# Who adds the last six batches: one share add moved to GpSimd, one matmul group moved to VectorE

## The chip, the core and the metric

One core of a Trainium2 chip runs the whole program. The metric is device time in microseconds (us) of one execution; the median of three runs of the kernel before is 844.27 us (842.95 to 844.43). TensorE is called PE (its weight loads PEld), VectorE DVE, ScalarE ACT, GpSimd POOL, and the queue that issues the transfers SP.

## The reference, cut to what matters

```python
def reference(x, adj, L0_gnn_bias, L0_gnn_gumbel):      # x: (64, 128, 1024) float32
    h = jnp.maximum(_layernorm(x, axis=-1), 0.0)
    x = x + _L0_gnn_ref(h, adj, L0_gnn_bias, L0_gnn_gumbel)
    return x

# in _L0_gnn_ref(x, weight, bias, gumbel)
    xp = jnp.transpose(x, (2, 0, 1))
    x_avg = xs.mean(axis=1)                              # mean of h over the 64 batches
    x_norm = x_avg / jnp.maximum(jnp.linalg.norm(x_avg, axis=-1, keepdims=True), 1e-12)
    sim = (x_norm @ x_norm.T + 1.0) * 0.5
    ...                                                  # a graph from sim and gumbel, its weights Wn
    xw = jnp.einsum('nbt,to->nbo', xp, weight)
    out = jnp.einsum('sd,sbt->dbt', Wn, xw) + bias
```

The graph can only be made once the mean of `h` over all 64 batches is there. The change is in the last stretch of that mean.

## The kernel before

**Stage one: the sum of h.** The 64 batches (each 128 partitions x 1024 columns, float32) stream through a ring `x1` of four slots of four batches: 16 groups, numbered g = 0 to 15, batch q = 0 to 3 in each. For each group DVE takes the moments (`statistics`), POOL, with one reciprocal from DVE, makes scale and shift by a Newton step (`moments`, `normalise`), and ACT turns each batch into h in place (`h1`, L534, counted by `h1_ready`). The sum over the batches is made in two places. PE adds three batches of a group into PSUM by matmuls with the identity (`sum_rest`, `sum_element`, L1118; a float32 matmul of 512 columns is two records, so a batch is four). POOL adds the fourth into the SBUF tile `share` (`sum_last`, L476, counted by `share_summed`). Group g lies in slot g % 4.

**The end of the sum.** The last two groups, 14 (slot 2) and 15 (slot 3), are dealt out otherwise. Scale and shift of group 15 are made on DVE, by five small instructions in a chain (L792 to L801, each 128x4, from L792's `newton_a` to L801's shift, which gives `affine_ready` its last count); POOL only makes `neg_mean` and `var_half` for them (L453, L455). PE adds batches 1, 2, 3 of group 14 and batches 0, 1 of group 15. DVE adds batch 0 of group 14 (L804), normalises batches 2 and 3 of group 15 (L807, without the maximum) and adds them with the maximum (L812). Then DVE adds PSUM and `share` into `total`, in two halves of the columns, both behind one semaphore `sum_done` (L815 to L817).

**What follows.** ACT squares each half (L561), PE sums the squares (L1154, eight matmuls for each half), and a chain of short steps on all engines leads to the similarity matmuls (L1182), their comparison with the noise on DVE (L850), the masks (L856, with POOL's L512) and the weights. In PE's queue six of the eight column blocks of the projection of one kept batch (L1135) stand between the sum and L1154. POOL makes the noise (L494, eight pieces) behind a wait on the last `share_summed`, then `h_lo` of two batches (L504), for which ACT makes `h` and `h_hi` (L579, L583) ahead of its copies `adj_t` (L632). SP loads the Gumbel numbers over the ring's slots as they come free (L387): pieces 6 and 7 go where batches 0, 1 and 2, 3 of group 14 were, and the loads of x for stage two (L389) stand behind them in SP's queue. Stage two, from about 172 us to the end, is a loop over pairs of batches in which PE (L1252) has nearly no gap.

The order of work on each engine is written out by hand. Nothing below is moved by a scheduler.

Of the kernel before, what the change touches and what calls it, by code (L numbers as in the profile page):

```python
# [5 lines left out]
ALU = mybir.AluOpType  # L6
# [44 lines left out]
def gnn_program(nc, x, weight, bias, gumbel, out):  # L51
    B, T, N = x.shape
    P = 128
    S = N // P
    H = N // 2
    G = 4
    RING = 4
    STEPS = B // G // RING
# [16 lines left out]
    with ExitStack() as ctx:  # L75
# [22 lines left out]
        ident = keep("ident", [P, P])  # L98
# [53 lines left out]
        x1 = place(r, "x1", [P, RING, G, N], F32)  # L152
# [16 lines left out]
        q = region(22 * ROW)  # L169
        share = place(q, "share", [P, N], F32)  # L170
# [19 lines left out]
        ps = ctx.enter_context(nc.psum_tensor("ps", [P, 4, N], F32))  # L190
        SUM, NORMS, ROWS, FEATS, Y = 0, 1, 2, 3, 3
        HALVES = (slice(0, H), slice(H, N))
# [41 lines left out]
        h1_ready = sem("h1_ready")  # L234
        pair_summed = [sem(f"pair_summed{pair}") for pair in range(2)]
        h_last = sem("h_last")
        share_summed = sem("share_summed")
        sum_done = sem("sum_done")
# [115 lines left out]
        def _(sp):  # L354
# [25 lines left out]
            for c in range(S):  # L380
                if c >= 2:

                    done = B // G - RING + (c - 2) // 2 + 1
                    sp.wait_ge(pair_summed[c % 2], done)
                    if c % 2 == (0 if c // 2 == RING - 1 else 1):
                        sp.wait_ge(share_summed, done)
                sp.dma_start(gumbel_of(c), gumbel_rows[:, c]).then_inc(pairs_in[c], 16)  # L387
            def load(b, slot):
# [35 lines left out]
        def _(pool):  # L424
# [20 lines left out]
            def moments(j, k):  # L445

                g = j * RING + k
                mean, var = (mean_var[:, k % 2, :, n] for n in range(2))
                pool.wait_ge(mean_var_ready, (g + 1) * G)
                pool.tensor_tensor(var_eps[:], var, c_eps[:], ALU.add).then_inc(var_eps_ready, 1)  # L450
                if not isinstance(g, int) or g:
                    pool.wait_ge(affine_ready, g)
                pool.tensor_tensor(neg_mean[:], mean, c_neg[:], ALU.mult).then_inc(newton_step, 1)  # L453
                pool.wait_ge(var_eps_ready, g + 1)
                pool.tensor_tensor(var_half[:], var_eps[:], c_half[:], ALU.mult).then_inc(newton_step, 1)  # L455
# [30 lines left out]
            for k in range(RING - 1):  # L486
                normalise(STEPS - 1, k, group_kept(k))
                sum_last((STEPS - 1) * RING + (k - 1), (k - 1) % RING)
            moments(STEPS - 1, RING - 1)

            def make_noise(c):

# [1 line left out]
                pool.tensor_tensor(noise[:, c], gumbel_of(c)[:, :, 1], gumbel_of(c)[:, :, 0],  # L494
                                   ALU.subtract).then_inc(noise_ready, 1)

            pool.wait_ge(share_summed, B // G + 1)
            for c in range(S):
                make_noise(c)

# [225 lines left out]
        def _(dve):  # L726
# [72 lines left out]
            dve.tensor_tensor(scale, newton_c[:], inv0[:], ALU.mult).then_inc(last_step, 1)  # L799
            dve.wait_ge(last_step, 4)  # L800
            dve.tensor_tensor(shift, neg_mean[:], scale, ALU.mult).then_inc(affine_ready, 1)  # L801
            dve.wait_ge(h1_ready, B - 2 * G + 1)
            dve.wait_ge(share_summed, B // G - 2)
            dve.tensor_tensor(share[:], share[:], x1[:, RING - 2, 0], ALU.add).then_inc(share_summed, 1)  # L804
            dve.wait_ge(affine_ready, B // G)
            for q in (2, 3):
                dve.tensor_scalar(x1[:, RING - 1, q], x1[:, RING - 1, q], scale[:, q:q + 1], shift[:, q:q + 1],  # L807
                                  ALU.mult, ALU.add).then_inc(h_last, 1)
            for n, q in enumerate((2, 3)):
                dve.wait_ge(h_last, n + 1)  # L810
                dve.wait_ge(share_summed, B // G - 1 + n)
                dve.scalar_tensor_tensor(out=share[:], in0=x1[:, RING - 1, q], scalar=0.0, in1=share[:],  # L812
                                         op0=ALU.max, op1=ALU.add).then_inc(share_summed, 1)
            dve.wait_ge(share_summed, B // G + 1)
            dve.wait_ge(sum_done, 1)  # L815
            for half in HALVES:
                dve.tensor_tensor(total[:, half], ps[:, SUM, half], share[:, half], ALU.add).then_inc(total_ready, 1)  # L817


# [282 lines left out]
        def _(pe):  # L1102
# [10 lines left out]
            turn(w_in[:])  # L1113
            pe.wait_ge(w_cols_ready, 1)
            turn(w_cols[:])
            def sum_element(k, q, stop=False):
                for half in range(2):
                    mm = pe.matmul(ps[:, SUM, half * H:half * H + H], ident[:],  # L1118
                                   x1[:, k, q, half * H:half * H + H], start=False, stop=stop)
                return mm  # L1120

            def sum_rest(j, k, first=0):
                for q in range(first, first + G - 1):
                    pe.wait_ge(h1_ready, (j * RING + k) * G + q + 1)
                    mm = sum_element(k, q)
                    if q == 1 or q == first + G - 2:
                        mm.then_inc(pair_summed[q // 2], 1)

            with pe.Fori(0, STEPS - 1) as j:
# [7 lines left out]
                if S - 1 in nodes:  # L1137
                    mm.then_inc(y_done, 1)

            for k in range(RING - 1):  # L1140
                sum_rest(STEPS - 1, k, first=1 if k == RING - 2 else 0)

            pe.wait_ge(h1_ready, B - G + 1)
            sum_element(RING - 1, 0)
            pe.wait_ge(h1_ready, B - G + 2)
            sum_element(RING - 1, 1, stop=True).then_inc(sum_done, 1)
            pe.wait_ge(w_full_ready, 1)
            project_kept(0, range(0, 6))

# [1 line left out]
            for s in range(S):  # L1151
                if s % KS == 0:
                    pe.wait_ge(avg_sq_ready, s // KS + 1)
                mm = pe.matmul(ps[0:S, NORMS, 0:P], chunk_cols[:, s], avg_sq[:, s * P:s * P + P],  # L1154
                               start=(s == 0), stop=(s == S - 1))
# [186 lines left out]
```

## Time and profile before

| | |
|---|---|
| median of 3 runs | 844.27 us |
| the profiled execution | 848.61 us, span 846.70 us |
| PE busy | 816.7 us, 96% of the span |
| DVE, ACT, POOL busy | 699.6, 444.6, 244.3 us |
| mean granted TensorE clock | 0.981 |
| last chain, by engine | PE 82%, issue 10%, DVE 5% |

The table is read like this: over the whole span PE is the bound, but the stretch that the change touches lies between 94 and 105 us, where four engines hand work to each other. Whatever that stretch gains or loses is passed on through a chain of dependent steps to the loop, and from there to the end. Times in the rows are counted from the start of the span.

### The profile page before, as it was taken

The numbers are of one execution on the slowest core, as the hardware profiler recorded it, in microseconds if no ns is written. First come the engines' busy times: TensorE is split into PE (matmuls) and PEld (weight loads), VectorE is DVE, ScalarE is ACT, GpSimd is POOL, SyncE is SP. The second block draws the span as 40 slices with busy tenths as digits, with TensorE's granted clock in tenths as the row PEclk, the third lists the DMA queues.
The fourth block names the chain that finished last, engine by engine and source line by source line (L and its number), as shares of the span: only waits on it lengthen the run. The fifth ranks groups of instructions, "written<-read, shape, count | busy, mean of one in ns | idle before, by whom it ended". The sixth has DMA issues, their size and how long they took to land.

```text
span 846.7 us, 14063 instructions
## 1 busy us (share of the span) xinstructions
PE 816.7 (96%) x4694; PEld 420.1 (50%) x4694; DVE 699.6 (83%) x1006; ACT 444.6 (53%) x590; POOL 244.3 (29%) x234
## 2 busy tenths in 40 slices
PE   3999999888999999999999999999999999999997
PEld 1444474434555555555555555555555555555553
DVE  6999867988888888888888888888888888888884
ACT  3889757954444444444444444444444444444440
POOL 3777571002222222222222222222222222222220
PEclk7999989989999999999999999999999999999999
DMA  8999940002222222222222222222222222222212
GB/s 352 342 402 415 423 203 1 0 26 101 100 100 101 100 101 101 100 100 101 100 100 101 100 100 101 100 101 101 100 100 101 100 101 101 100 100 100 100 50 99
DMA packets 28954, 110.52 MB, mean 131 GB/s; under 512 B 2904, under 2 KB 3040, under 8 KB 27872
## 3 DMA queue, kind: packets, MB, share of 16 engines
q1 hardware_dynamic: 28896, 109.66, 34.8%
q8 instruction: 47, 0.77, 0.4%
q14 instruction: 11, 0.09, 0.0%
HBM read 76.09 MB, written 33.56 MB: 129 GB/s over the span
## 4 chain that ended last, share of the span: by engine, by line
PE 82%; issue 10%; DVE 5%; ACT 1%; DMA 1%; POOL 1%; DVEq 0%; POOLq 0%; ACTq 0%; SPq 0%
PE ps L1252 65%; PE ps L1118 4%; PE ps L1232 3%; PE ps L1234 3%; PE ps L1233 3%; DVE halves L775 2%; PE ps L1182 1%; DVE halves L769 1%; DMA x<-in_x_dram 1%; ACT x L534 1%; PE ps L1110 0%; POOL h_lo L504 0%; ACT adj_t L632 0%; DVE result L1024 0%; DVE adj L850 0%
## 5 line engine op out<-in xcount | busy, mean ns | idle before, releaser
L1252 PE MATMUL ps<-right,left 128*128 128x512 f16 x2688 | 593.8, 380 | 5.1 <-ACT left L606 2.5
L1252 PEld LDWEIGHTS ps<-right,left 128*128 128x128 f16 x2688 | 260.3, 98 | 311.7 <-ACT left L606 4.4
L504 POOL TENSOR_TENSOR h_lo<-h,h_hi 128x1024 f16<-128x1024 f32 x62 | 165.6, 2672 | 520.1 <-ACT h_hi L583 520.1
L606 ACT CAST left<-z 128x512 f16<-128x512 f32 x217 | 125.7, 616 | 189.8 <-DVE z L979 109.1
L999 DVE TENSOR_TENSOR left<-z,left 128x512 f16<-128x512 f32 x217 | 143.4, 684 | 21.6 <-ACT left L606 21.6
L1024 DVE SCALAR_TENSOR_TENSOR result<-result,bias_sb,x 128x1024 f32<-128x1024 f32 (+1 forms) x65 | 138.0, 2124 | 0.1
L579 ACT ACTIVATE h<-x,norms 128x1024 f32<-128x1024 f32 x62 | 76.8, 1239 | 95.1 <-POOL h_lo L504 94.3
L1118 PE MATMUL ps<-x,ident 128*128 128x512 f32 x188 | 85.1, 613 | 10.7 <-ACT x L534 10.7
L1232 PE MATMUL ps<-w_hi,h_hi 128*128 128x128 f16 x496 | 87.5, 221 | 2.2 <-DVE degree L921 2.0
L1234 PE MATMUL ps<-w_hi,h_lo 128*128 128x128 f16 x496 | 87.6, 221 | 0.0
L1233 PE MATMUL ps<-w_lo,h_hi 128*128 128x128 f16 x496 | 87.6, 221 | 0.0
L966 DVE TENSOR_TENSOR z<-ps,dinv_y 128x1024 f32<-128x1024 f32 x62 | 75.5, 1217 | 0.0
L1006 DVE TENSOR_TENSOR ps<-u,ps 128x512 f32<-128x512 f32 x32 | 22.3, 696 | 61.8 <-ACT u L618 61.8
L534 ACT ACTIVATE x<-x,norms 128x1024 f32<-128x1024 f32 x62 | 72.1, 1230 | 2.3 <-POOL norms L471 2.3
L1014 DVE TENSOR_TENSOR result<-ps,dinv_row 128x512 f32<-128x512 f32 x96 | 65.6, 683 | 2.6 <-PE ps L1252 2.6
L583 ACT CAST h_hi<-h 128x1024 f16<-128x1024 f32 x62 | 64.8, 1046 | 2.0
L1118 PEld LDWEIGHTS ps<-x,ident 128*128 128x128 f32 x188 | 35.9, 195 | 59.3 <-issue 39.2
L1232 PEld LDWEIGHTS ps<-w_hi,h_hi 128*128 128x128 f16 x496 | 48.9, 99 | 10.8 <-DVE degree L921 2.2
L1233 PEld LDWEIGHTS ps<-w_lo,h_hi 128*128 128x128 f16 x496 | 48.9, 99 | 7.1
L1234 PEld LDWEIGHTS ps<-w_hi,h_lo 128*128 128x128 f16 x496 | 49.0, 99 | 0.0
L624 ACT COPY u<-ps 128x512 f32<-128x512 f32 x32 | 18.8, 586 | 50.6 <-PE ps L1252 50.6
L769 DVE BATCH_NORM_STATS2 halves<-x 128x6 f32<-128x512 f32 x64 | 42.0, 656 | 1.5 <-DMA x<-in_x_dram 1.1
(146 smaller groups left out, 558.6 us busy)
## 6 DMA issues: line engine op xcount, KB each, us to landing
x<-in_x_dram SPq DMA_DIRECT2D x66, 512.0 KB, 3.9
out_dram<-result SPq DMA_DIRECT2D x63, 512.0 KB, 2.8
x<-in_x_dram SPq DMA_DIRECT2D x31, 1024.0 KB, 7.1
x<-in_L_gnn_gumbel_dram SPq DMA_DIRECT2D x6, 1024.0 KB, 10.5
pairs<-in_L_gnn_gumbel_dram SPq DMA_DIRECT2D x2, 1024.0 KB, 8.6
dinv_row<-dinv_dram SPq DMA_DIRECT2D x1, 512.0 KB, 3.8
out_dram<-result SPq DMA_DIRECT2D x2, 256.0 KB, 2.5
w_in<-in_adj_dram SPq DMA_DIRECT2D x1, 64.0 KB, 1.9
```

The costliest lines, as they stand in the source:

```text
L504: pool.tensor_tensor(h_lo[:, parity], h[:], h_hi[:, parity], ALU.subtract).then_inc(h_lo_ready, 1)
L534: act.activation(x1[:, k, q], x1[:, k, q], ACT.Relu, scale=scale, bias=shift).then_inc(h1_ready, 1)
L579: act.activation(h[:], x2[slot][:], ACT.Relu, scale=scale, bias=shift).then_inc(h_ready, 1)
L606: act.copy(left[:, parity, k, 0], z[:, of]).then_inc(left_hi_ready, 1)
L966: dve.tensor_tensor(of.rearrange("p e (c n) -> p e c n", n=P), y_bank(e).rearrange("p (e c n) -> p e c n", c=KS, n=P), dinv_rows.rearrange ...
L999: dve.tensor_tensor(left[:, parity, k, 1], z[:, LEFT[k]], left[:, parity, k, 0], ALU.subtract).then_inc(left_lo_ready, 1)
L1024: dve.scalar_tensor_tensor(out=result[:, e, cols_], in0=result[:, e, cols_], scalar=bias_sb[:, 0:1], in1=x2[slot][:, cols_], op0=ALU.add, ...
L1118: mm = pe.matmul(ps[:, SUM, half * H:half * H + H], ident[:], x1[:, k, q, half * H:half * H + H], start=False, stop=stop)
L1232: pe.matmul(out_, h_hi[:, e, node], w_hi[:], start=True, stop=False)
L1233: pe.matmul(out_, h_hi[:, e, node], w_lo[:], start=False, stop=False)
L1234: mm = pe.matmul(out_, h_lo[:, e, node], w_hi[:], start=False, stop=True)
L1252: mm = pe.matmul(bank(BANK[k]), left[:, parity, k, left_part, i * P:i * P + P], right[:, right_half, i, RIGHT[k]], start=(k in OPENS and n ...
```

## The change

It moves three things. POOL adds batch 0 of group 14, right behind its `var_half` for group 15, where DVE added it before. DVE adds batch 3 of group 14, behind its two normalisations, where PE added it before. The semaphore `sum_done` counts the two halves of the PSUM sum apart, and each half of `total` waits only for its own. The waits of SP before Gumbel pieces 6 and 7 and of POOL before the noise follow the new counts of `share_summed` (18 instead of 17 at the end).

```diff
@@ sync
                     sp.wait_ge(pair_summed[c % 2], done)
-                    if c % 2 == (0 if c // 2 == RING - 1 else 1):
+                    if c // 2 == RING - 1:
+                        sp.wait_ge(share_summed, done + c % 2)
+                    elif c % 2:
                         sp.wait_ge(share_summed, done)
@@ gpsimd
             moments(STEPS - 1, RING - 1)
+            pool.wait_ge(h1_ready, B - 2 * G + 1)
+            pool.tensor_tensor(share[:], share[:], x1[:, RING - 2, 0], ALU.add).then_inc(share_summed, 1)
...
-            pool.wait_ge(share_summed, B // G + 1)
+            pool.wait_ge(share_summed, B // G + 2)
@@ vector
-            dve.wait_ge(h1_ready, B - 2 * G + 1)
-            dve.wait_ge(share_summed, B // G - 2)
-            dve.tensor_tensor(share[:], share[:], x1[:, RING - 2, 0], ALU.add).then_inc(share_summed, 1)
             dve.wait_ge(affine_ready, B // G)
             for q in (2, 3):
                 dve.tensor_scalar(x1[:, RING - 1, q], x1[:, RING - 1, q], scale[:, q:q + 1], shift[:, q:q + 1],
                                   ALU.mult, ALU.add).then_inc(h_last, 1)
+            dve.wait_ge(h1_ready, B - G)
+            dve.wait_ge(share_summed, B // G - 1)
+            dve.tensor_tensor(share[:], share[:], x1[:, RING - 2, G - 1], ALU.add).then_inc(share_summed, 1)
             for n, q in enumerate((2, 3)):
                 dve.wait_ge(h_last, n + 1)
-                dve.wait_ge(share_summed, B // G - 1 + n)
+                dve.wait_ge(share_summed, B // G + n)
...
-            dve.wait_ge(share_summed, B // G + 1)
-            dve.wait_ge(sum_done, 1)
-            for half in HALVES:
+            dve.wait_ge(share_summed, B // G + 2)
+            for n, half in enumerate(HALVES):
+                dve.wait_ge(sum_done, n + 1)
                 dve.tensor_tensor(total[:, half], ps[:, SUM, half], share[:, half], ALU.add).then_inc(total_ready, 1)
@@ tensor
-            for k in range(RING - 1):
-                sum_rest(STEPS - 1, k, first=1 if k == RING - 2 else 0)
+            for k in range(RING - 2):
+                sum_rest(STEPS - 1, k)
+            sum_rest(STEPS - 1, RING - 2, elements=(1, 2))
...
             pe.wait_ge(h1_ready, B - G + 2)
-            sum_element(RING - 1, 1, stop=True).then_inc(sum_done, 1)
+            for half in range(2):
+                sum_half(RING - 1, 1, half, stop=True).then_inc(sum_done, 1)
```

On POOL the place is the end of stage one (`x_101` is the ring `x1`). Before, the noise follows the small instructions of group 15:

```order
L453 TENSOR_TENSOR neg_mean<-mean_var,c_neg 128x4 [waits affine_ready]
L455 TENSOR_TENSOR var_half<-var_eps,c_half 128x4 [waits var_eps_ready]
L494 TENSOR_TENSOR noise<-pairs 128x1024 [waits pairs_in0,share_summed]
L494 TENSOR_TENSOR noise<-pairs 128x1024 [waits pairs_in1]
L494 TENSOR_TENSOR noise<-x_101 128x1024 [waits pairs_in2]
```

With the change the same place on POOL (its lines are two higher up to `moments`, four higher behind it):

```order
L455 TENSOR_TENSOR neg_mean<-mean_var,c_neg 128x4 [waits affine_ready]
L457 TENSOR_TENSOR var_half<-var_eps,c_half 128x4 [waits var_eps_ready]
L493 TENSOR_TENSOR share<-share,x_101 128x1024 [waits h1_ready]
L498 TENSOR_TENSOR noise<-pairs 128x1024 [waits pairs_in0,share_summed]
L498 TENSOR_TENSOR noise<-pairs 128x1024 [waits pairs_in1]
```

The share add now stands between `var_half` and the noise.

On DVE the place is from the Newton chain of group 15 to `total`; `inv_76` is the tile `inv0`, `x_101` the ring `x1`. Before:

```order
L792 TENSOR_TENSOR newton_a<-inv_76 128x4 [waits inv0_ready]
L795 TENSOR_TENSOR newton_b<-newton_a,var_half 128x4 [waits newton_step,last_step]
L797 TENSOR_TENSOR newton_c<-c_three,newton_b 128x4 [waits last_step]
L799 TENSOR_TENSOR norms<-newton_c,inv_76 128x4 [waits last_step]
L801 TENSOR_TENSOR norms<-neg_mean,norms 128x4 [waits last_step]
L804 TENSOR_TENSOR share<-share,x_101 128x1024 [waits share_summed,h1_ready]
L807 TENSOR_SCALAR x_101<-x_101,norms 128x1024 [waits affine_ready]
L807 TENSOR_SCALAR x_101<-x_101,norms 128x1024
L812 SCALAR_TENSOR_TENSOR share<-x_101,share 128x1024 [waits share_summed,h_last] x2
L817 TENSOR_TENSOR total<-ps,share 128x512 [waits sum_done,share_summed]
L817 TENSOR_TENSOR total<-ps,share 128x512
```

With the change, behind the same Newton chain:

```order
L805 TENSOR_TENSOR norms<-neg_mean,norms 128x4 [waits last_step]
L808 TENSOR_SCALAR x_101<-x_101,norms 128x1024 [waits affine_ready]
L808 TENSOR_SCALAR x_101<-x_101,norms 128x1024
L812 TENSOR_TENSOR share<-share,x_101 128x1024 [waits share_summed,h1_ready]
L816 SCALAR_TENSOR_TENSOR share<-x_101,share 128x1024 [waits share_summed,h_last] x2
L821 TENSOR_TENSOR total<-ps,share 128x512 [waits sum_done,share_summed]
L821 TENSOR_TENSOR total<-ps,share 128x512 [waits sum_done]
```

DVE still has one plain add, but of another batch and behind the two normalisations, and the second half of `total` has a wait of its own. On PE four records of L1118 (one batch) are gone ahead of L1135, and nothing else stands elsewhere.

## Rows read from the trace of the kernel before

**Rows 1.** The chain that ended last, in order of time (start, length, engine and tile), 94 to 106 us.
```profile
94.64 9.01 PE ps L1118 x20
...
103.75 0.70 DVE total L817
...
105.25 1.91 PE ps L1154 x16
```
**Rows 2.** Timeline, DVE, 95 to 102 us: start, length, line, operation, tiles.
```profile
95.57 0.16 DVE L792 TENSOR_TENSOR newton_a<-inv 128x4 f32<-128x4 f32 x1
...
96.35 0.16 DVE L801 TENSOR_TENSOR norms<-neg_mean,norms 128x4 f32<-128x4 f32 x1
96.43 1.22 DVE L804 TENSOR_TENSOR share<-share,x 128x1024 f32<-128x1024 f32 x1
97.58 0.81 DVE L807 TENSOR_SCALAR x<-x,norms 128x1024 f32<-128x1024 f32 x1
...
99.02 1.22 DVE L812 SCALAR_TENSOR_TENSOR share<-x,share 128x1024 f32<-128x1024 f32 x1
100.34 1.23 DVE L812 SCALAR_TENSOR_TENSOR share<-x,share 128x1024 f32<-128x1024 f32 x1
```
**Rows 3.** Timeline, ACT, the two batches of group 15.
```profile
97.49 2.36 ACT L534 ACTIVATE x<-x,norms 128x1024 f32<-128x1024 f32 x2
```
**Rows 4.** Timeline, PE, 96 to 105 us.
```profile
96.51 7.13 PE L1118 MATMUL ps<-x,ident 128*128 128x512 f32 x16
103.48 1.50 PE L1135 MATMUL ps<-w_full,x 128*128 128x128 f32 x12
```
**Rows 5.** Timeline, POOL, 92 to 103 us (in brackets the idle time before).
```profile
92.40 2.37 POOL L476 TENSOR_TENSOR share<-share,x 128x1024 f32<-128x1024 f32 x1 [0.73 <-ACT x L534]
...
95.03 0.20 POOL L453 TENSOR_TENSOR neg_mean<-mean_var,c_neg 128x4 f32<-128x4 f32 x1
95.19 0.20 POOL L455 TENSOR_TENSOR var_half<-var_eps,c_half 128x4 f32<-128x4 f32 x1
101.65 1.90 POOL L494 TENSOR_TENSOR noise<-pairs 128x1024 f32<-128x1024 f32 x1 [6.26 <-DVE share L812]
```
**Rows 6.** Timeline, stage two, POOL and DVE, 302 to 310 us.
```profile
305.59 3.25 POOL L504 TENSOR_TENSOR h_lo<-h,h_hi 128x1024 f16<-128x1024 f32 x1 [12.82 <-ACT h_hi L583]
302.57 1.27 DVE L1024 SCALAR_TENSOR_TENSOR result<-result,bias_sb,x 128x1024 f32<-128x1024 f32 x1
...
306.77 3.15 DVE L1024 SCALAR_TENSOR_TENSOR result<-result,bias_sb,x 128x1024 f32<-128x1024 f32 x1
```
**Rows 7.** Timeline, the masks, POOL and DVE, 126 to 133 us.
```profile
131.99 0.29 POOL L512 TENSOR_SCALAR_AFFINE_SELECT nmask<-nmask 128x128 bf16<-128x128 bf16 x1 [0.96 <-DVE nmask L856]
126.20 0.68 DVE L856 TENSOR_TENSOR nmask<-adj,adj_t 128x1024 bf16<-128x1024 bf16 x1
...
132.07 0.76 DVE L856 TENSOR_TENSOR nmask<-adj,adj_t 128x1024 bf16<-128x1024 bf16 x1 [0.22 <-ACT adj_t L632]
```
**Rows 8.** Transfers by kind: count, size of one, median us to landing.
```profile
x<-in_L_gnn_gumbel_dram SPq DMA_DIRECT2D x6, 1024.0 KB, 10.5
```
**Rows 9.** Timeline, ACT and DVE, 118 to 126 us.
```profile
118.73 1.24 ACT L579 ACTIVATE h<-x,norms 128x1024 f32<-128x1024 f32 x1 [2.48 <-POOL h_lo L504]
...
122.87 1.01 ACT L632 CAST adj_t<-ps 128x1024 bf16<-128x1024 f32 x1 [1.81 <-PE ps L1176]
124.77 1.01 ACT L632 CAST adj_t<-ps 128x1024 bf16<-128x1024 f32 x1 [0.89 <-PE ps L1176]
119.03 4.13 DVE L850 TENSOR_TENSOR adj<-ps,noise 128x512 bf16<-128x512 f32 x6 [0.40 <-PE ps L1182]
```
**Rows 10.** Stretches: length, PE busy, granted clock share, DMA share, GB/s.
```profile
91.20:94.70 3.50, 2.53 (x7) 1.00 1.00 421
...
163.00:166.30 3.30, 1.32 (x22) 1.00 0.00 0
166.30:170.00 3.70, 2.92 (x23) 0.51 0.00 0
```

More of the change, by code:

```diff
@@ L1115, in _, with sum_half, sum_rest @@
             turn(w_cols[:])
[L1116 to L1123, printed above, removed]
+            def sum_half(k, q, half, stop=False):
+                return pe.matmul(ps[:, SUM, half * H:half * H + H], ident[:], x1[:, k, q, half * H:half * H + H],
+                                 start=False, stop=stop)
+            def sum_rest(j, k, elements=range(G - 1)):
+                for q in elements:
                     pe.wait_ge(h1_ready, (j * RING + k) * G + q + 1)
-                    mm = sum_element(k, q)
-                    if q == 1 or q == first + G - 2:
+                    sum_half(k, q, 0)
+                    mm = sum_half(k, q, 1)
+                    if q in (1, 2):
                         mm.then_inc(pair_summed[q // 2], 1)
@@ L1138, in project_kept @@
                     mm.then_inc(y_done, 1)
-            for k in range(RING - 1):
-                sum_rest(STEPS - 1, k, first=1 if k == RING - 2 else 0)
+            for k in range(RING - 2):
+                sum_rest(STEPS - 1, k)
+            sum_rest(STEPS - 1, RING - 2, elements=(1, 2))
             pe.wait_ge(h1_ready, B - G + 1)
-            sum_element(RING - 1, 0)
+            for half in range(2):
+                sum_half(RING - 1, 0, half)
             pe.wait_ge(h1_ready, B - G + 2)
-            sum_element(RING - 1, 1, stop=True).then_inc(sum_done, 1)
+            for half in range(2):
+                sum_half(RING - 1, 1, half, stop=True).then_inc(sum_done, 1)
             pe.wait_ge(w_full_ready, 1)
```

## The prediction

> **What bounds the kernel now.** PE is busy for nearly the whole span, but the change lies in a stretch where four engines wait for each other, so I read the chain that ended last there, and then each engine's timeline beside it. In the chain the reader is to see PE's twenty records of the identity sum (five batches of four), then at once the first half of `total` on DVE at 103.75, and 1.50 us behind it PE's sum of squares at 105.25 [rows 1]. From there the chain is a row of short steps that each wait for the one before, down to the loop of stage two, so what L1154 gains or loses goes to the end of the kernel. DVE was done with its last share add at 100.34 + 1.23 = 101.57 [rows 2] and then waited some 2.2 us for PE. PE's sum is the bound of this place, by 2.2 us and no more: the next one is DVE's own chain.
>
> **The change on PE.** One batch of five goes: four records. Sixteen records take 7.13 us from the first start to the last end [rows 4], at 0.43 us from start to start, so four are 1.72 us and eight take 7.13 - 8 x 0.43 = 3.69 us. PE would then not be fed without a gap: batch 2 of group 14 lasts from 96.51 to about 98.5, and group 15's batches come from ACT at 97.49 + 1.23 = 98.72 and, 1.13 later, 99.85 [rows 3, 4]. With a release of 0.05 the eight records run from 98.77 to 102.46, and the first half, two records earlier, is done at 101.60. Nothing new binds so far: the sum would be 1.2 us earlier for the second half, 2.0 for the first.
>
> **The change on DVE, if nothing holds it.** The share add of 1.22 us leaves its place behind L801 and comes back behind the two normalisations. The normalisation waits only for L801 and would start one step of the chain behind it: the four steps from 95.57 to 96.35 are 0.20 each, so 96.55. The two take 99.02 - 97.58 = 1.44, so the add starts at 97.99, and its own wait (batch 3 of group 14, ready one ACT step before 98.72, at 97.59) is over. It now waits on nothing of PE's. An add that waits for the one before it on `share` starts 1.32 later (99.02 to 100.34) [rows 2]: 99.31, 100.63, and the first half of `total` 101.95. That is 1.80 us earlier than 103.75. L1154 would come 1.50 later, at 103.45, but PE's six projections, 1.50 us long and begun 0.16 before the last sum record ends [rows 4], run from 102.30 to 103.80 less their tail of about 0.15, so some 0.2 us is lost there: 1.6 us gained. This is one bound of the whole.
>
> **The change on POOL.** POOL gets an add of 2.37 us. Its small instructions start 0.15 apart (95.03, 95.19) [rows 5], and its batch 0 was ready before PE took batch 1 at 94.64 [rows 1], so the add starts at 95.34 and ends at 97.71. POOL sat idle there for 6.26 us [rows 5], so its own time costs nothing. But its place is the trouble: it begins 0.23 us ahead of `newton_a` on DVE, at 95.57, and covers the whole Newton chain [rows 2].
>
> What happens to a DVE instruction with two SBUF inputs beside a POOL `tensor_tensor` is shown in stage two. L1024 takes 1.27 us at 302.57, and 3.15 at 306.77, where POOL's L504 runs from 305.59 to 308.84. Its end, 309.92, less 1.27 is 308.65: it did nothing until 0.19 us before POOL's end, then ran at full speed [rows 6]. The masks show the same with short ones: L856 takes 0.68 alone and 0.76 where POOL's L512 started 0.08 ahead of it; its end, 132.83, less 0.68 is 132.15, 0.13 before POOL's end at 132.28 [rows 7]. So it is not a sharing of speed but a full wait for the POOL instruction that came first. POOL's earlier share adds did no such harm, since what ran beside them was `bn_stats`, with one input.
>
> The Newton instructions all have two SBUF inputs (`newton_a` reads `inv0` twice). No row shows one of only four columns beside a long POOL instruction, so both ends are kept: held for nothing, or held like L1024 and L856. I take the second; the rows are alike for 1024 and for 128 columns of POOL's work, and nothing in them scales with the size of the DVE instruction. The Trainium skill (SBUF — State Buffer, section "Who interferes with whom") says that a DVE instruction with two SBUF inputs contends with a GpSimd instruction that reads SBUF, and that the first one keeps the shared ports for its whole length. By that rule, which names no smallest size, this change gives back what it removes; the trace agrees with it in the two places just read.
>
> **The sum, with the hold.** `newton_a` gets going 0.16 us (between 0.13 and 0.19) before 97.71, so at 97.55, not 95.57: 1.98 late. L801 starts at 98.33 and ends at 98.49. From there:
> - The first normalisation starts at 98.53, the add at 99.97, the two last adds at 1.22 + 0.10 behind each other, 101.29 and 102.61, the first half of `total` at 103.93. Before it was 103.75: **0.18 us later**.
> - ACT's batches of group 15 wait for the same scale and shift. They start at 98.52 instead of 97.49 and are ready at 99.75 and 100.88. PE adds them from 99.80 to 99.80 + 3.69 = 103.49; the first half is done at 102.63. Both lie ahead of `total` (103.93 and 104.54), by 1.3 and by 1.0 us. The halving of `sum_done` is so worth nothing here.
> - The projections run from about 103.33 to 104.83, under the wait for the squares at 103.93 + 1.50 = 105.43. Nothing.
>
> L1154 thus starts at 105.43 instead of 105.25, +0.18 us. What PE was relieved of, 1.72 us, has become waiting.
>
> **What is late next.** The noise waits for the last share add: 103.84 + 0.08 instead of 101.65, 2.27 late [rows 5]. Its eight pieces end at about 118.8 instead of 116.5. The fifth to tenth comparison start from 119.03 at 0.69 apart, so the eighth, which needs the last piece, is at 121.1: 2.3 us of cover. Behind the noise POOL makes `h_lo`, and ACT's second `h` waits for it: 121.00 instead of 118.73. Its `h_hi` then ends at 122.87 - 1.81 + 2.27 = 123.33, and `adj_t` is taken up some 0.3 us late; the next copy had 0.89 us of idle time before it and takes that up [rows 9]. If that cover were gone it would cost at most those 0.3 us. SP's piece 7 now waits for DVE's add, to about 101.2, and before for PE's batch 3, to about 100.3. A piece of 1 MB takes 2.5 us at 421 GB/s [rows 10], yet lands 10.5 us after issue [rows 8], so some four are always in flight, and 0.9 us of lateness, for the x loads behind it too, finds the DMA engines busy anyway. Nothing.
>
> So: 848.61 us of the profiled execution + 0.18 = 848.8; it lies 4.3 above the median of the runs, and the same difference on the median gives 844.27 + 0.18 = 844.45.
>
> **The rivals.**
> - *Nothing holds DVE* (the hold needs a longer DVE instruction, or POOL's add starts late enough for the chain to slip by). Then the bound above: 1.6 us faster, 842.7. Against it stand rows 6 and 7; for it, only that no four-column instruction was seen. Chance 0.09.
> - *Only the first normalisation is held*: the Newton chain passes, L807 waits from 96.55 to 97.55, then 98.99, 100.31, 101.63, and `total` at 102.95: 0.8 faster, 843.5. L807 takes 0.81 for 1024 columns where the adds take 1.22 [rows 2], so it runs in a faster mode, and no row shows it beside POOL. The same section of the Trainium skill has it that a `tensor_scalar` in a mode with two ports contends as well. Chance 0.06.
> - *TensorE's clock falls*, the other side. PE now idles from 98.5 to 99.8, 1.3 us, where it idled not at all. Before, a wait of 1.0 us in the stretch 91.2 to 94.7 left the clock at 1.00; 2.0 us idle in the stretch 163.0 to 166.3 was followed by 0.51, 1.2 GHz [rows 10]. If the new wait decides like the latter, each of the eight sum records takes 0.43 more. The first half then is 6 x 0.43 = 2.6 later, less 1.3 of cover, the second 3.4 less 1.0 = 2.4, and L1154 behind it: some 2.3 us on top, 846.8. Between 1.0 and 2.0 us the trace doesn't say where it turns, and 1.3 is nearer to the first. Chance 0.08.
>
> **How the numbers follow.** My forecast has 0.74, these three 0.23, and 0.03 are left for something not seen. 0.2% of this time, 1.7 us, is about what a measurement of this kernel can tell from no change; the three runs before already span 1.5. The likeliest case is 844.45, with 0.8 to either side for such scatter. The range reaches over the unheld bounds to 842.8 and part of the way to the fall of the clock, 845.8. Faster by over 1.7 us needs the unheld case and some luck: 0.07. Slower by as much needs the clock: 0.08. Within: 0.85.
>
> **What would show it.** In the profile after: `newton_a` on DVE some 2.1 us long, ending at POOL's share add's end; ACT idle for 1 us ahead of the last two batches; PE idle for about 1.3 us ahead of the last eight sum records; no wait of `total` for PE; noise from 103.9. The prediction is wrong if `newton_a` stays at 0.16, if `total` starts before 103, or if the granted clock is below 1.00 between 99 and 105 us.

## The result

The changed kernel takes 845.42 us (median of 22 runs, 844.16 to 847.73), the kernel before 844.46 us (22 runs beside them, 842.23 to 846.48). The ratio is 1.0014, with a 95% interval of 1.0007 to 1.0020: slower by 1.2 us, between 0.6 and 1.7. Single runs of either kernel spread by 4 us, so the profiles below carry the argument: the steps of one stretch repeat in them to 0.02 us.

The profiled execution of the changed kernel took 847.73 us (span 845.9 us), a little less than that of before, although its stage one ended later: `var_eps` of group 15 starts at 96.25, before at 94.89. Nothing that was changed lies ahead of it, so times of the end of the sum are counted from there. In the trace of before:

```profile
94.89 0.20 POOL L450 TENSOR_TENSOR var_eps<-mean_var,c_eps 128x4 f32<-128x4 f32 x1
```

In the trace of the changed kernel, POOL's timeline (start, length, line, operation, tiles, in brackets the idle time before) answers to [rows 5]:

```profile
96.25 0.20 POOL L452 TENSOR_TENSOR var_eps<-mean_var,c_eps 128x4 f32<-128x4 f32 x1 [0.75 <-DVE mean_var L785]
...
96.55 0.20 POOL L457 TENSOR_TENSOR var_half<-var_eps,c_half 128x4 f32<-128x4 f32 x1
96.70 2.36 POOL L493 TENSOR_TENSOR share<-share,x 128x1024 f32<-128x1024 f32 x1
105.32 1.90 POOL L498 TENSOR_TENSOR noise<-pairs 128x1024 f32<-128x1024 f32 x1 [6.26 <-DVE share L816]
```

The share add starts 0.15 behind `var_half` and ends at 99.06. DVE's timeline at the same place answers to [rows 2]:

```profile
96.72 0.18 DVE L764 RECIPROCAL inv<-stdev 128x4 f32<-128x4 f32 x1 [0.55 <-ACT stdev L533]
96.93 2.15 DVE L796 TENSOR_TENSOR newton_a<-inv 128x4 f32<-128x4 f32 x1
99.12 0.17 DVE L799 TENSOR_TENSOR newton_b<-newton_a,var_half 128x4 f32<-128x4 f32 x1
...
99.71 0.16 DVE L805 TENSOR_TENSOR norms<-neg_mean,norms 128x4 f32<-128x4 f32 x1
99.91 1.54 DVE L808 TENSOR_SCALAR x<-x,norms 128x1024 f32<-128x1024 f32 x2
101.36 1.22 DVE L812 TENSOR_TENSOR share<-share,x 128x1024 f32<-128x1024 f32 x1
102.69 2.56 DVE L816 SCALAR_TENSOR_TENSOR share<-x,share 128x1024 f32<-128x1024 f32 x2
105.28 1.29 DVE L821 TENSOR_TENSOR total<-ps,share 128x512 f32<-128x512 f32 x2
```

`newton_a`, four columns wide, is 2.15 us long and ends with POOL's add; before it was 0.16. The reciprocal just ahead of it, with one SBUF input, starts 0.02 us behind POOL's add and takes 0.18 us, as it does in before. Everything behind `newton_a` follows without a gap, and `total` no longer waits for PE. ACT and PE answer to [rows 3, 4]:

```profile
99.91 2.38 ACT L538 ACTIVATE x<-x,norms 128x1024 f32<-128x1024 f32 x2 [0.95 <-DVE norms L805]
```

```profile
101.20 3.70 PE L1121 MATMUL ps<-x,ident 128*128 128x512 f32 x8 [1.34 <-ACT x L538]
104.74 1.50 PE L1138 MATMUL ps<-w_full,x 128*128 128x128 f32 x12
106.77 0.49 PE L1160 MATMUL ps<-avg_sq,chunk_cols 128*8 128x128 f32 x3 [0.53 <-ACT avg_sq L565]
```

The 1.72 us that PE was spared stand there as a wait of 1.34 for ACT and one of 0.53 for the squares, which was 0.27 before. From `var_eps` to the squares' matmul it is 10.52 us, before 10.36 (105.25 less 94.89) [rows 1]. This place costs 0.16 us. The interval begins at 0.6, so something else costs too.

The noise begins at 105.32. It was 2.10 us ahead of `total` before [rows 1, 5], now it is 0.04 behind. The chain behind it on POOL and ACT answers to [rows 9]:

```profile
116.43 3.75 POOL L498 TENSOR_TENSOR noise<-x 128x1024 f32<-128x1024 f32 x2
120.14 2.15 POOL L508 TENSOR_TENSOR h_lo<-h,h_hi 128x1024 f16<-128x1024 f32 x1
```

```profile
122.40 1.24 ACT L583 ACTIVATE h<-x,norms 128x1024 f32<-128x1024 f32 x1 [3.25 <-POOL h_lo L508]
123.68 1.05 ACT L587 CAST h_hi<-h 128x1024 f16<-128x1024 f32 x1
124.63 1.92 ACT L636 CAST adj_t<-ps 128x1024 bf16<-128x1024 f32 x2
```

Before, both first `adj_t` copies waited for PE, 1.81 and 0.89 us [rows 9]. Here neither does: two stand back to back behind `h_hi`. And POOL's second `h_lo` now lies beside the first mask on DVE (L860, two SBUF inputs). POOL, then DVE:

```profile
124.80 2.16 POOL L508 TENSOR_TENSOR h_lo<-h,h_hi 128x1024 f16<-128x1024 f32 x1 [2.52 <-ACT h_hi L587]
```

```profile
126.41 1.10 DVE L860 TENSOR_TENSOR nmask<-adj,adj_t 128x1024 bf16<-128x1024 bf16 x1
127.43 1.27 DVE L854 TENSOR_TENSOR adj<-ps,noise 128x512 bf16<-128x512 f32 x2
128.63 0.67 DVE L860 TENSOR_TENSOR nmask<-adj,adj_t 128x1024 bf16<-128x1024 bf16 x1
```

Alone such a mask takes 0.68 us [rows 7]. The first one here takes 1.10: its end, 127.51, less 0.68 is 126.83, 0.13 before POOL's `h_lo` ends at 126.96. It is the hold on `newton_a` once more, and DVE comes to the second mask (128.63) without idle time, so what the second mask waits for is the end of this hold and not the second copy.

The clock matters for what the lateness costs. Stretches of this execution (length, PE busy, granted clock share, DMA share, GB/s), and one of the first profile of before:

```profile
97.90:101.20 3.30, 1.96 (x4) 1.00 1.02 425
101.20:105.00 3.80, 3.80 (x11) 1.00 1.01 427
...
114.20:117.60 3.40, 3.40 (x10) 0.50 1.00 408
117.60:121.00 3.40, 3.40 (x16) 1.00 0.15 63
```

```profile
111.70:118.60 6.90, 6.39 (x17) 0.51 0.64 264
```

The new wait did not bring the clock down: it is 1.00 up to the end of the sum. But in the similarity matmuls it was at 1.2 GHz from 114.2 to 117.6 here, and in the first profile of before from 111.7 to about 118.6, twice as long. There PE was so late by itself that ACT and POOL were done in time.

### The profile page after: what moved, and what is told of

It is laid out like the page before. It is cut to its first block, busy times and chain, and to the rows that moved or that the text cites. A ratio compares the mean times of both kernels' runs of the same rounds, so it can differ in the third digit from the quotient of the medians.

```text
span 845.9 us, 14057 instructions
## 1 busy us (share of the span) xinstructions
PE 813.3 (96%) x4690; PEld 417.0 (49%) x4690; DVE 701.5 (83%) x1006; ACT 444.6 (53%) x590; POOL 246.4 (29%) x235
## 4 chain that ended last, share of the span: by engine, by line
PE 79%; issue 10%; DVE 5%; DMA 3%; POOL 2%; ACT 1%; DVEq 0%; POOLq 0%; SPq 0%; ACTq 0%
PE ps L1258 65%; PE ps L1238 3%; PE ps L1240 3%; PE ps L1239 3%; DMA x<-in_x_dram 3%; DVE halves L779 2%; PE ps L1121 1%; PE ps L1188 1%; DVE halves L773 1%; POOL share L478 1%; PE ps L1114 0%; POOL h_lo L508 0%; ACT adj_t L636 0%; DVE result L1028 0%; ACT x L538 0%
## 5 line engine op out<-in xcount | busy, mean ns | idle before, releaser
L1010 DVE TENSOR_TENSOR ps<-u,ps 128x512 f32<-128x512 f32 x32 | 22.3, 696 | 61.8 <-ACT u L622 61.8
```

## The experiments

Two theories were tried. **H**: POOL's share add holds back every DVE instruction with two SBUF inputs that comes while it runs, down to four columns; its rival is that DVE is held whatever it reads, or by something else in the change. **N**: what remains of the 1.2 us comes from the late start of the noise, through `h_lo` and `adj_t` to the masks; its rival is that this lateness is hidden and the rest is scatter. Ten more versions ran, and both kernels once more. Where a ratio is given, it is to the kernel before on the same chip, 12 runs against 35; POOL's part, the split, and both kernels once more have a single run each, so of these only the profile counts.

**The Newton chain through PSUM.**

```diff
-            invert(last)
...
-            dve.tensor_tensor(newton_a[:], inv0[:], inv0[:], ALU.mult).then_inc(last_step, 1)
...
+            dve.reciprocal(p_inv, stdev[:]).then_inc(inv0_ready, 1)
+            dve.reciprocal(inv0[:], stdev[:]).then_inc(inv0_ready, 1)
...
+            dve.tensor_tensor(p_a, p_inv, inv0[:], ALU.mult).then_inc(last_step, 1)
...
-            dve.tensor_tensor(scale, newton_c[:], inv0[:], ALU.mult).then_inc(last_step, 1)
...
+            dve.tensor_tensor(p_scale, p_c, inv0[:], ALU.mult).then_inc(last_step, 1)
+            dve.tensor_tensor(scale, p_c, inv0[:], ALU.mult).then_inc(last_step, 1)
...
-            dve.tensor_tensor(shift, neg_mean[:], scale, ALU.mult).then_inc(affine_ready, 1)
+            dve.tensor_tensor(shift, neg_mean[:], p_scale, ALU.mult).then_inc(affine_ready, 1)
```

Each tile `p_...` is four columns in PSUM; every small instruction then reads one operand from PSUM and one from SBUF.

> The changed kernel, with the Newton chain of group 15 on DVE kept off the second SBUF input: the reciprocal is written to SBUF and to PSUM, and every small instruction reads one operand from PSUM and one from SBUF (one more instruction for the PSUM copy of the scale). Theory H (POOL's share add holds a DVE instruction with two SBUF inputs until it ends): no instruction of the chain is held, newton_a takes about 0.2 us in place of 2.15, and the squares' matmul (L1154 of before, L1160 of after) starts 9.0 to 9.7 us behind var_eps of group 15, where the kernel before has 10.37 and the changed one 10.52: some 0.8 us faster than before if the first normalisation is held, 1.4 if not. Rival: any DVE instruction behind the start of POOL's add is held, whatever it reads; then newton_a stays near 2.1 us and the stretch at 10.5 or more.

Its POOL add and its DVE chain, in the timeline:

```profile
95.22 2.36 POOL L493 TENSOR_TENSOR share<-share,x 128x1024 f32<-128x1024 f32 x1
```

```profile
95.52 0.17 DVE L799 TENSOR_TENSOR ps<-ps,inv 128x4 f32<-128x4 f32 x1
...
96.40 0.16 DVE L809 TENSOR_TENSOR norms<-neg_mean,ps 128x4 f32<-128x4 f32 x1
96.59 1.54 DVE L812 TENSOR_SCALAR x<-x,norms 128x1024 f32<-128x1024 f32 x1
```

The same instructions, in the same place beside the same POOL add, with one operand in PSUM: 0.16 or 0.17 us each. That settles H against its first rival. The first normalisation, of one SBUF input but in its fast mode, was held: it takes 1.54 us where it takes 0.81 in before [rows 2], and its end less 0.81, 97.32, lies shortly before POOL's end at 97.58. Squares 9.41 us behind `var_eps`: 0.95 us faster than before at this place. The ratio is 0.9991 (0.9978 to 1.0003), which by itself would not prove a gain.

**POOL's add behind the Newton chain.**

```diff
-            pool.wait_ge(h1_ready, B - 2 * G + 1)
+            pool.wait_ge(affine_ready, B // G)
             pool.tensor_tensor(share[:], share[:], x1[:, RING - 2, 0], ALU.add).then_inc(share_summed, 1)
```

> The changed kernel, with POOL's share add behind the last affine_ready, so behind the Newton chain. Theory H: the chain is not held (newton_a 0.16), POOL's add runs from about 96.6 to 98.95 of before's time beside the normalisations and DVE's share add, which needs its result anyway, starts at 99.0; squares 9.4 to 9.6 us behind var_eps, 0.8 to 0.9 faster than before, if the normalisations pass; if the normalisation in its fast mode is held by POOL too, its first takes some 2.9 us or the second some 2, and the squares come at 10.3 to 10.9. Rival (whatever POOL adds here costs DVE the same 2 us): 10.5 or more with the chain itself long.

```profile
97.50 2.36 POOL L493 TENSOR_TENSOR share<-share,x 128x1024 f32<-128x1024 f32 x1 [1.21 <-DVE norms L805]
```

```profile
96.48 0.16 DVE L796 TENSOR_TENSOR newton_a<-inv 128x4 f32<-128x4 f32 x1
...
97.46 3.68 DVE L808 TENSOR_SCALAR x<-x,norms 128x1024 f32<-128x1024 f32 x2
```

The chain is free, and the normalisations pay instead: 3.68 us for the two, 2.95 of it the first. DVE's started 0.04 us ahead of POOL's and was still the one held. Squares 10.68 us behind `var_eps`, 0.16 worse than the change itself; ratio 1.0005 (0.9993 to 1.0016). My first case, in which the normalisations pass, was wrong; the second was right.

**POOL's part alone.** In the kernel before, batch 0 of group 14 goes to POOL; PE keeps its five batches.

```diff
             moments(STEPS - 1, RING - 1)
+            pool.wait_ge(h1_ready, B - 2 * G + 1)
+            pool.tensor_tensor(share[:], share[:], x1[:, RING - 2, 0], ALU.add).then_inc(share_summed, 1)
...
-            dve.wait_ge(h1_ready, B - 2 * G + 1)
-            dve.wait_ge(share_summed, B // G - 2)
-            dve.tensor_tensor(share[:], share[:], x1[:, RING - 2, 0], ALU.add).then_inc(share_summed, 1)
```

> The kernel before with only batch 0 of group 14 moved from DVE to POOL; PE keeps its five batches. Theory H: newton_a 2.15 us long although PE's part is untouched; ACT's batches of group 15 come 1 us late, which PE, still busy with group 14, covers, so total and the squares stay where they are (10.37 behind var_eps), and the noise starts 0.9 to 1.0 us later than before. Rival (newton_a is long because of what PE or DVE were given): 0.16.

```profile
94.92 2.15 DVE L794 TENSOR_TENSOR newton_a<-inv 128x4 f32<-128x4 f32 x1
...
99.35 2.55 DVE L811 SCALAR_TENSOR_TENSOR share<-x,share 128x1024 f32<-128x1024 f32 x2
103.11 0.69 DVE L816 TENSOR_TENSOR total<-ps,share 128x512 f32<-128x512 f32 x1 [1.21 <-PE ps L1117]
```

The hold is there with nothing else changed, and `total` still waits 1.21 us for PE: squares at 10.37, the noise 0.97 later.

**DVE's part alone.** From the changed kernel: DVE takes batch 3 from PE and keeps batch 0, POOL gets nothing.

```diff
-            pool.wait_ge(h1_ready, B - 2 * G + 1)
-            pool.tensor_tensor(share[:], share[:], x1[:, RING - 2, 0], ALU.add).then_inc(share_summed, 1)
...
+            dve.wait_ge(h1_ready, B - 2 * G + 1)
+            dve.wait_ge(share_summed, B // G - 2)
+            dve.tensor_tensor(share[:], share[:], x1[:, RING - 2, 0], ALU.add).then_inc(share_summed, 1)
             dve.wait_ge(affine_ready, B // G)
```

> The changed kernel without POOL's part: DVE adds batch 0 of group 14 where it did before and batch 3 behind the normalisations, so it has four share adds of 1 us and more, and PE has four batches. Theory H: nothing is held; DVE's last share add ends near 103.0 of before's time, total starts 0.7 us earlier than before, the squares 0.7 us earlier (9.6 to 9.8 us behind var_eps), noise 1.3 us later than before. Rival (PE's clock or wait is what costs): the squares no earlier than in the changed kernel (10.5).

```profile
95.83 0.16 DVE L794 TENSOR_TENSOR newton_a<-inv 128x4 f32<-128x4 f32 x1
...
103.20 1.29 DVE L822 TENSOR_TENSOR total<-ps,share 128x512 f32<-128x512 f32 x2
```

Nothing is held. Squares 9.55 us behind `var_eps`, just under the 9.6 to 9.8 expected and 0.81 earlier than before: relieving PE by a batch is worth that much as long as POOL stays out. The split of `sum_done`, which this version keeps, has no part in it: `total` follows DVE's own adds without idle time. Ratio 0.9988 (0.9977 to 0.9999).

**The split of `sum_done` alone**, in the kernel before.

```diff
-            dve.wait_ge(sum_done, 1)
-            for half in HALVES:
+            for n, half in enumerate(HALVES):
+                dve.wait_ge(sum_done, n + 1)
                 dve.tensor_tensor(total[:, half], ps[:, SUM, half], share[:, half], ALU.add).then_inc(total_ready, 1)
...
-            sum_element(RING - 1, 1, stop=True).then_inc(sum_done, 1)
+            for half in range(2):
+                pe.matmul(ps[:, SUM, half * H:half * H + H], ident[:], x1[:, RING - 1, 1, half * H:half * H + H],
+                          start=False, stop=True).then_inc(sum_done, 1)
```

> The kernel before with only the two halves of sum_done counted apart. PE's sum stays as long. The first half of total should start 0.86 us (two records) earlier, 8.0 us behind var_eps where before has 8.86, the second 0.6 earlier; but the squares' matmul stands behind PE's six projections, which end 0.2 us before it now: it starts only 0.1 to 0.2 earlier, 10.2 us behind var_eps. Rival (the split is worth its two records): 9.5.

The first half of `total` came 0.85 us earlier, the squares at 10.03, 0.33 earlier and not 0.1 to 0.2: they start 2.02 behind `total`, when the projections leave PE. In the changed kernel the split does nothing, as DVE is last there for both halves.

**The noise late, in the kernel before.**

```diff
-            pool.wait_ge(share_summed, B // G + 1)
+            pool.wait_ge(total_ready, 1)
             for c in range(S):
                 make_noise(c)
```

> The kernel before, with POOL's noise behind the first half of total instead of the last share add, so that it starts 104.5 and not 101.65, 2.8 us later; nothing of the sum is touched. Theory N (the noise and what hangs behind it, h_lo, ACT's second h and adj_t, have less cover than I gave them, and its lateness of 2.3 us makes most of the 1 us that the changed kernel is slower): 0.5 to 1.5 us slower than before, with adj_t of the second block starting behind ACT's h_hi and not behind PE. Rival (that lateness is hidden, as predicted): within 0.4 us of before.

POOL, then DVE:

```profile
123.39 2.13 POOL L504 TENSOR_TENSOR h_lo<-h,h_hi 128x1024 f16<-128x1024 f32 x1 [2.52 <-ACT h_hi L583]
```

```profile
124.26 1.82 DVE L856 TENSOR_TENSOR nmask<-adj,adj_t 128x1024 bf16<-128x1024 bf16 x1 [0.61 <-ACT adj_t L632]
```

Ratio 1.0009 (0.9995 to 1.0023), inconclusive as a time: it excludes neither theory. Its profile isn't: the first mask waits 0.61 us for its `adj_t` copy and is then held until just before `h_lo` ends at 125.52; `total` to second mask is 24.03 us, noise to second mask 23.26, and the clock is not low at all behind 110 us. So the noise sets the second mask here.

**The kept batch moved back.** ACT's `h` and `h_hi` and POOL's `h_lo` of the second kept batch go behind the eight `adj_t` copies and the eight selects, so the noise chain no longer stands ahead of `adj_t`, and no `h_lo` lies beside the first mask. It was tried on four kernels.

```diff
             act.wait_ge(noise_ready, 2)
-            high_fixed(3)
             for s in range(S):
                 act.wait_ge(sym_done, s + 1)
                 act.copy(adj_t[:, s], ps[:, TURN_SLOT[s]]).then_inc(adj_t_ready, 1)
+            high_fixed(3)
```

(and `low_h(3, 1)` on POOL in the same way.) On the changed kernel:

> The changed kernel, with the second kept batch (ACT's h and h_hi, POOL's h_lo) behind the eight adj_t copies and the eight affine_selects instead of ahead of them; it computes the same. In five profiles so far the second mask on DVE started 23.3 us behind the first noise piece. Theory N (noise, h_lo, ACT's second h and h_hi, adj_t is the chain that binds there once the noise starts late): the second mask then follows the comparisons, 22.3 to 22.7 us behind the first half of total in an execution whose clock doesn't fall, where the changed kernel has 23.35; adj_t of the first block waits for PE; 0.7 to 1.1 us faster than the changed kernel, so about equal to before (0 to +0.4). Rival (the kept batch in ACT's queue cost nothing, the extra 1 us is elsewhere): no change against the changed kernel, some 1 us over before.

```profile
120.87 1.01 ACT L635 CAST adj_t<-ps 128x1024 bf16<-128x1024 f32 x1 [4.39 <-PE ps L1182]
122.71 1.01 ACT L635 CAST adj_t<-ps 128x1024 bf16<-128x1024 f32 x1 [0.84 <-PE ps L1182]
```

Both copies wait for PE again. Ratio 0.9985 (0.9973 to 0.9998), against 1.0014 without the move: 2.4 us between two comparisons that are uncertain by 0.6 and 1.1 us. The 0.7 to 1.1 that I expected lies at the edge of that. The second mask came 22.89 us behind `total`, with the clock low for 3.4 us, a case for which I had named no number. On the kernel before:

> The kernel before with the same move alone. Theory N: its noise starts 2.1 us ahead of total, so the chain had 1.1 us of cover even without a fall of the clock; the second mask is at 22.3 behind total with or without the move: within 0.4 us of before. Rival (the kept batch stands in the way in this kernel as well): 0.5 us or more faster.

Ratio 0.9988 (0.9974 to 1.0002): neither my 0.4 nor the rival's 0.5 is excluded. The second mask came 21.43 us behind `total` and not 22.3, a miss of 0.9 us in what the comparisons alone need; what the kernel without the move does, the next profiles say. With the move in both, the changed kernel stands at 844.11 us and the kernel before at 844.67 (medians of 12 runs each, on one chip): it is no longer the slower one, as N has it, though the intervals of the two ratios overlap.

**Both kernels once more**, for second profiles.

> The kernel before once more, for a second profile. With theory N and the profiles so far, the time from the first half of total to the second mask depends on how long the clock is low behind 110 us: about 21.4 us if it isn't, 22.9 if for 3.4 us, 24.4 if for 6.8 us, since its noise chain (second mask not before noise + 23.3, that is total + 21.2) never binds. Rival: it is at 23.3 behind total, like the changed kernel.

> The changed kernel once more, for a second profile. Theory N: from total to the second mask 23.35 us, if the clock is not low or only for 3.4 us behind 110 us, and 24.4 if it is low for 6.8 us. newton_a 2.15 us again, the squares 10.52 behind var_eps. Rival: 21.4 without a fall of the clock.

ACT in the second profile of before, then in that of the changed kernel:

```profile
114.56 1.25 ACT L579 ACTIVATE h<-x,norms 128x1024 f32<-128x1024 f32 x1 [2.22 <-DMA x<-in_x_dram]
...
120.56 1.05 ACT L583 CAST h_hi<-h 128x1024 f16<-128x1024 f32 x1
121.52 1.92 ACT L632 CAST adj_t<-ps 128x1024 bf16<-128x1024 f32 x2
```

```profile
121.99 1.05 ACT L587 CAST h_hi<-h 128x1024 f16<-128x1024 f32 x1
122.94 1.92 ACT L636 CAST adj_t<-ps 128x1024 bf16<-128x1024 f32 x2
```

In before, too, `adj_t` can queue behind the kept batch, though its noise is early. What the first `h_lo` waited for there was ACT:

```profile
117.03 2.15 POOL L504 TENSOR_TENSOR h_lo<-h,h_hi 128x1024 f16<-128x1024 f32 x1 [1.35 <-ACT h_hi L583]
```

and ACT had waited 2.22 us for the load of x. So `h_lo` has two feeders, the last noise piece and the load of x. The masks, in the second profile of before and then in that of the changed kernel:

```profile
123.80 0.68 DVE L856 TENSOR_TENSOR nmask<-adj,adj_t 128x1024 bf16<-128x1024 bf16 x1
```

```profile
123.98 1.81 DVE L860 TENSOR_TENSOR nmask<-adj,adj_t 128x1024 bf16<-128x1024 bf16 x1 [0.62 <-ACT adj_t L636]
```

In before the first mask has neither idle time nor a hold: POOL's second `h_lo` ends at 123.85. The second mask is at 22.80, as expected for a clock that is low for 3.4 us; the queueing copies cost nothing in this execution. In the changed kernel the mask waits for its copy and is then held by `h_lo`. All profiles in one table; times are us, from start to start, but for the last column:

| kernel | `var_eps` to squares | clock low in the similarity | `total` to first `h_lo` | `total` to second mask | first mask, length |
|---|---|---|---|---|---|
| before, first profile | 10.36 | 6.8 us | 12.71 | 24.36 | 0.68 |
| before, second | 10.37 | 3.4 us | 14.12 | 22.80 | 0.68 |
| before, kept batch moved | 10.37 | no | 12.96 | 21.43 | 0.68 |
| POOL's part alone | 10.37 | no | 14.92 | 23.39 | 1.81 |
| split alone | 10.03 | no | 14.24 | 22.73 | 1.54 |
| noise late | 10.36 | no | 15.59 | 24.03 | 1.82 |
| changed, first | 10.52 | 3.4 us | 14.86 | 23.35 | 1.10 |
| changed, second | 10.53 | no | 14.86 | 23.33 | 1.81 |
| changed, kept batch moved | 10.51 | 3.4 us | 14.86 | 22.89 | 0.68 |
| add behind the chain | 10.68 | no | 14.85 | 23.32 | 1.81 |
| chain through PSUM | 9.41 | 3.4 us | 14.85 | 23.35 | 1.10 |
| DVE's part alone | 9.55 | no | 14.85 | 23.32 | 1.81 |
| chain through PSUM, kept batch moved | 9.41 | 3.4 us | 14.86 | 23.03 | 0.68 |
| DVE's part alone, kept batch moved | 9.55 | 3.4 us | 14.86 | 22.81 | 0.68 |

In the eight profiles whose first mask is longer than 0.68 us, its end less 0.68 lies 0.13 or 0.14 us before the end of POOL's second `h_lo`, whether the noise or the load of x was what came late. That is why the second mask comes 8.5 us behind the start of the first `h_lo` in all eight. In the changed kernel this `h_lo` starts at a fixed 14.86 behind `total`, right behind the noise, since all noise waits for the last share add. With the clock never low the second mask comes 1.9 us later in the changed kernel (23.33) than in before with the kept batch moved (21.43): the first mask starts 0.86 us later, behind its copy, and lasts 1.13 us longer. The move takes both away at once; only the profiles tell them apart.

My statement that in before this chain never binds is wrong for the versions whose noise also starts ahead of `total`, POOL's part and the split: with the load of x late and the clock never low, their second masks come at 23.39 and 22.73. The kernel before itself was never profiled without a fall of the clock. From its two starts of `h_lo`, 12.71 and 14.12, and the 8.5 us I estimate 21.4 (the comparisons' own limit) to 22.6 for it.

**The versions that keep the gain.** The kept batch moved back in the two kernels whose sum was faster.

> The changed kernel with the Newton chain over PSUM and with the kept batch moved back. From the single profile of the first: total 0.95 earlier than before; with theory N that comes through to the masks: 0.7 to 1.0 us faster than before, 0.5 to 1 faster than the one without the move. If the kept batch cost nothing, both are alike.

> PE's batch given to DVE, nothing to POOL, and the kept batch moved back. Total 0.81 earlier than before, the second mask 22.3 to 22.7 behind total in an execution whose clock doesn't fall: 0.5 to 0.8 us faster than before. Rival as above: like the same kernel without the move.

Ratios 0.9973 (0.9961 to 0.9986) and 0.9972 (0.9958 to 0.9986); medians 842.96 and 842.87 us against 845.28. Both beat the kernel before, by 2.3 us, and both ratios lie clear of the changed kernel's. That is more than the 0.5 to 1.0 I gave them. Against the changed kernel with the move (844.11 us on the same chip) they gain 1.15 and 1.24 us, where the profiles have the squares 1.10 and 0.96 earlier: the sum's gain comes through. Against before the end of the sum gives 0.95 and 0.81 us by the profiles; the rest, 1.3 to 1.6 us, comes with the move by subtraction, and that alone showed 1.0 with an interval from a gain of 2.2 to a loss of 0.2.

## Why the prediction held, and where it did not

The time lies in the range, and its sign was right; its likeliest value, 0.18 us over before, lies under the measured interval. That the range held is luck in part: its upper end was there for scatter and for a fall of the clock in the sum, not for the cost that came. Point by point:

- **PE's batch and DVE's order.** Eight records were predicted at 3.69 us, took 3.70; the wait ahead of them 1.3, was 1.34; ACT's 1.0, was 0.95. Held.
- **The hold on the Newton chain.** Predicted from L1024 and L856 [rows 6, 7]: `newton_a` some 2.1 us, was 2.15. The experiment through PSUM shows that it is the second SBUF input that counts, and that four columns are held like 1024. By the rule of the Trainium skill (SBUF — State Buffer, section "Who interferes with whom") a `tensor_scalar` in a two-port mode contends with GpSimd too, and whoever issues first keeps the ports. The trace agrees with the first half, 3.68 us for two beside POOL's add against 1.53. The second half doesn't show as cleanly: DVE's normalisation started at 97.46, POOL's add at 97.50, and DVE was held. Starts in the profile 0.04 us apart may not be the order in which the ports are asked for; no run here shows more.
- **The sum.** L1154 0.18 us later was predicted, 0.16 measured. Held. The rival without a hold fell, and so did the falling clock: 1.00 through the wait of 1.34 us.
- **What is late next: this step failed.** The noise's 2.27 us of lateness was right (2.31), but not "If that cover were gone it would cost at most those 0.3 us". Two things were missing. I read the cover of `adj_t` from one execution, in which the similarity matmuls had run at 1.2 GHz for 6.8 us, and so PE was late by itself. And I followed the lateness on ACT to `adj_t`, but not on POOL: its second `h_lo` slides over the first mask, which has two SBUF inputs and is held as [rows 7] had shown. With the clock low for 3.4 us the second mask is 0.55 later in the changed kernel (23.35 against 22.80): the first mask starts 0.24 us later and lasts 0.42 longer. Without a fall it is 1.9 later than the 21.43 of before with the kept batch moved, and by my estimate for before itself 0.7 to 1.9. With the clock low for 6.8 us before needs 24.36, more than the 23.35 that the changed kernel's chain over `h_lo` makes, so I take the term as 0 there; no profile has the changed kernel in that case. The term I put at 0 is so between 0 and 1.9 us, by the execution. With 0.16 that makes 0.2 to 2.1, and 1.2 was measured. That the term's mean is 1.0 follows from the total; how often the clock falls among the timed runs is not known, so the size is not shown, only the path.

## What to carry to other kernels

Before work is moved to GpSimd, look at what VectorE does in that time, and at what else on GpSimd becomes late by it and what that will then lie beside. In these traces an instruction with two SBUF inputs, or a `tensor_scalar` in its fast mode, that came beside a GpSimd `tensor_tensor` stood still until shortly before that one's end, down to four columns. The short chain with one operand in PSUM passed. And read a cover from more than one execution: slack ahead of a wait for TensorE can be nothing but its low clock.

## What the runs showed of the hardware

- A four-column `tensor_tensor` on DVE with two SBUF inputs took 2.15 us beside POOL's 2.36 us add, 0.17 with one input in PSUM; a four-column reciprocal with one SBUF input took 0.18 beside the same add.
- The first mask (128x1024 bf16, two SBUF inputs) took 1.10 to 1.82 us beside POOL's `h_lo` of 2.15 us, alone 0.68; its end less 0.68 lay 0.13 or 0.14 us before that of `h_lo` in eight profiles.
- Of nearly identical executions one has the clock at 1.2 GHz in the similarity matmuls for 6.8 us, another for 3.4, another not at all. From `total` to the second mask the kernel before took 24.36 us with the first and 22.80 with the second; with the kept batch moved it took 21.43 with the clock never low. It is a good part of the 4 us by which single runs differ.
